# Bias seeded into PSUM ahead of the convolution matmuls, first rounding product moved to GpSimd

## Chip, cores and metric

One core of a Trainium2 chip runs the whole program. The metric is the device time of one execution in microseconds; every time below is of that kind. Lower is better.

## What is computed

The input x has 128 sequences of 64 rows of 128 numbers. Four residual blocks follow each other, each on a layer-normalised x:

```
x = x + xattn0(layernorm(x), ctx)        # stage A: gelu(x ctx^T) * (x ctx^T), times ctx
x = x + ffn0(layernorm(x))               # stage B, the convolution stage
x = x + xattn1(layernorm(x), ctx)        # stage C: 16 heads, rope, alibi, softmax
x = x + ffn1(layernorm(x))               # stage D
```

The change lies in stage B. Its function, cut to what matters:

```python
def act_quant(x):
    scale = 127.0 / jnp.clip(jnp.max(jnp.abs(x), axis=-1, keepdims=True), 1e-05)
    return jnp.clip(jnp.round(x * scale), -128, 127) / scale
def weight_quant(w):
    scale = 1.0 / jnp.clip(jnp.mean(jnp.abs(w)), 1e-05)
    return jnp.clip(jnp.round(w * scale), -1, 1) / scale
h = bit_linear(x, w1)                    # act_quant(x) @ weight_quant(w1)^T, 128 -> 512
h = depthwise_conv1d(h) + conv_b         # 3 taps along the 64 rows, one filter for each of 512
h = silu(h)
return bit_linear(h, w2)                 # 512 -> 128
```

## The kernel before, in words

x stays in SBUF as 64 tiles of 128 rows (two sequences each), in 16 groups of G = 4 tiles. The four stages run one after the other over the 16 groups. Every engine has its own queue, written out by hand as one `body(i, c)` for each stage and engine; `run_stages` calls it for i = -2 to 17 and puts the middle iterations into a hardware loop. A body works on group i and, ahead of it, on groups i + 1 and i + 2; engines meet only at semaphores, and within an engine the order of the calls in the body is the order of execution.

In stage B the depthwise convolution is folded into the first weight: for each tap there is a matrix convT (ternary weight times tap, split into a high and a low f16 part). The quantised input is split into a high and a low f16 part too (vhl), transposed by TensorE, and copied by ScalarE (ACT) into vT once for each tap, shifted by a row. A hidden tile of 128 rows by 512 is then nine matmuls (three taps, by high-high, low-high, high-low) into one PSUM bank, HBANK = (1, 2, 6, 7) for t = 0 to 3.

One iteration i of stage B, engine by engine, in the order of the queues:

- TensorE (PE), for t = 0 to 3: `hidden(i, t)` with the nine matmuls (L932) and a tenth, of the bias in a 33-row operand, high part in row 0 and low part in row 32 (L935); `mm2`, the second linear layer of an earlier tile (L955); `tr_back`, the transposes of an earlier quantised hidden tile (L946). Behind t = 2 stands `front(i + 1)`, the eight transposes of vhl (L918), which wait for POOL's subtraction.
- ACT, for t = 0 to 3: at t = 3 two of the three tap copies of group i + 1 (L727); `act(i, t)`, Silu from PSUM to h (L738); at t = 3 the third tap copy; `back` of an earlier tile (L744); at t = 3 `ln_apply(i + 2)`, four activations that make the normalised n (L698).
- DVE: `add_out(i - 2)` (L451); `in_abs(i + 1)`, the absolute row maximum of n (L397); `scale_in(i + 1)`, nabs = maximum / 127 and its reciprocal qs (L402, L404); `quant_in(i + 1)`: vq = n * qs + MAGIC for four tiles (L415), vq = (vq - MAGIC) * nabs (L419), and its f16 high part (L423); `hid(i, 0)`, `hid(i, 1)`: the row maximum of a hidden tile and its scale (L428, L434, L436); the layer-norm sums of group i + 2 (L343 to L359); `hid(i, 2)`, `hid(i, 3)`.
- POOL (GpSimd): `low(i + 1)`, the low part vq - high (L562); `quant(i, 0)`, `quant(i, 1)`: hr = hinv * scale (L578) and hq = h * hs + HALF_MAGIC (L579); `power(i + 2)`, the inverse standard deviation (L546, L548); `quant(i, 2)`, `quant(i, 3)`.
- SP only issues DMAs. Stage B has none in its loop.

Stage D has the same shape without a convolution: there POOL makes the quantised input itself, from a small product (L568) and four scalings of 128x128 with f16 results (L570).

Of the kernel before, what the change touches and what calls it, by code (L numbers as in the profile page):

```python
# [16 lines left out]
ALU = mybir.AluOpType  # L17
# [3 lines left out]
P = 128  # L21
NB, SEQ, D = 128, 64, 128
HID = 512
HEADS, HD = 16, 8
TILES = NB * SEQ // P
G = 4
# [63 lines left out]
def program(nc, x, ctx_, w1a, conv_w, conv_b, w2a, w1b, w2b, tab, pads, out, stages="ABCD"):  # L90
    es = ExitStack()

    def sb(name, shape, dt=F32):
        return es.enter_context(nc.sbuf_tensor(name, shape, dt))

    def sem(name):
        return es.enter_context(nc.semaphore(name))
# [5 lines left out]
    with es:  # L103
# [19 lines left out]
        cbs = sb("cbs", [1, HID])  # L123
        cbl = sb("cbl", [1, HID], F16)
        bias33 = sb("bias33", [33, HID], F16)
        wk = sb("wk", [P, 2, 3, CH, D], F16)
        convT = sb("convT", [P, 2, 3, HID], F16)
        wT = sb("wT", [P, 3, HID], F16)
# [53 lines left out]
        bias_in, sets = sem("bias_in"), sem("sets")  # L182
        w_abs, w_tot, w_dve, w_ready = sem("w_abs"), sem("w_tot"), sem("w_dve"), sem("w_ready")
        w_tr, w_ev = sem("w_tr"), sem("w_ev")
        out_sem = sem("out_sem")


# [17 lines left out]
        for s in "BD":  # L205
            f[s] = {k: sem(f"{k}_{s}") for k in
                    ("q_chain", "v_hi", "front", "front_tr", "front_T", "hid", "hid_act", "h_chain", "h_scale", "h_q",
                     "h_tr", "h_T", "o_done", "in_scale")}

        c_ctx = [sem(f"c_ctx{c}") for c in range(CBUF)]  # L210
        c_rope, c_qr, c_kr = sem("c_rope"), sem("c_qr"), sem("c_kr")
# [73 lines left out]
        def _(v):  # L285
# [102 lines left out]
            def ffn(s):  # L388
                w = f[s]
                lag = BACK_LAG  # L390
                m1 = 0 if s == "B" else 2
                qc = 5 if s == "B" else 3

                def in_abs(i, p):

                    v.wait_ge(n_ready[s], i + 1)
                    V.tensor_reduce(nabs[:, :], n[:, p, :, :], AX.X, ALU.max, apply_absolute_value=True).then_inc(w["q_chain"], 1)  # L397

                def scale_in(i, p):

                    v.wait_ge(w["q_chain"], qc * i + 1)
                    V.tensor_scalar(nabs[:, :], nabs[:, :], 1e-5, 1.0 / 127.0, ALU.max, ALU.mult).then_inc(w["q_chain"], 1)  # L402
                    v.wait_ge(w["q_chain"], qc * i + 2)
                    V.reciprocal(qs[:, :], nabs[:, :]).then_inc(w["q_chain"], 1)  # L404
                    if s == "D":
                        V.tensor_scalar(rsc[:, p, :], nabs[:, :], wscale[:, m1:m1 + 1], None, ALU.mult).then_inc(w["in_scale"], 1)

                def quant_in(i, p):

                    if s == "D":  # L410
                        return
                    v.wait_ge(w["q_chain"], qc * i + 3)
                    wait(v, w["front_tr"], i)
                    for t in range(G):
                        o = V.tensor_scalar(vq[:, t, :], n[:, p, t, :], qs[:, t:t + 1], MAGIC, ALU.mult, ALU.add)  # L415
                    o.then_inc(w["q_chain"], 1)
                    v.wait_ge(w["q_chain"], qc * i + 4)
                    for t in range(G):
                        o = V.tensor_scalar(vq[:, t, :], vq[:, t, :], MAGIC, nabs[:, t:t + 1], ALU.subtract, ALU.mult)  # L419
                    o.then_inc(w["q_chain"], 1)  # L420
                    v.wait_ge(w["q_chain"], qc * i + 5)

                    V.tensor_copy(vhl[:, 0, :, :], vq[:, :, :]).then_inc(w["v_hi"], 1)  # L423

                def hid_max(i, t):

                    v.wait_ge(w["hid_act"], G * i + t + 1)
                    V.tensor_reduce(habs[:, t:t + 1], h[:, t, :], AX.X, ALU.max, apply_absolute_value=True).then_inc(w["h_chain"], 1)  # L428

                def hid_scale(i, t, tiles):  # L430

                    done = (tiles + 1) * ((G // tiles) * i + t // tiles)
                    v.wait_ge(w["h_chain"], done + tiles)
                    V.tensor_scalar(hinv[:, t:t + tiles], habs[:, t:t + tiles], 1e-5, 1.0 / 127.0, ALU.max, ALU.mult).then_inc(w["h_chain"], 1)  # L434
                    v.wait_ge(w["h_chain"], done + tiles + 1)
                    V.reciprocal(hs[:, t:t + tiles], hinv[:, t:t + tiles]).then_inc(w["h_scale"], tiles)  # L436

                def hid(i, t):

                    hid_max(i, t)  # L440
                    if s not in PAIRED:
                        hid_scale(i, t, 1)
                    elif t % 2:
                        hid_scale(i, t - 1, 2)

                def add_out(i, p):

                    v.wait_ge(w["o_done"], i + 1)
                    for t in range(G):
                        xt = xt_(i, t)  # L450
                        o = V.scalar_tensor_tensor(xt, ps[:, 4 + p, t * D:(t + 1) * D], hr[:, G * p + t:G * p + t + 1], xt, ALU.mult, ALU.add)  # L451
                    o.then_inc(x_done[s], 1)

                def body(i, c):
                    p = c % 2
                    if there(i - 2):
                        add_out(i - 2, p)
                    if there(i + 1):
                        in_abs(i + 1, 1 - p)
                        scale_in(i + 1, 1 - p)  # L460
                        quant_in(i + 1, 1 - p)
                    if there(i):
                        hid(i, 0)
                    if there(i):
                        hid(i, 1)
                    if there(i + 2):
                        ln_stats(s, i + 2)
                    if there(i):
                        hid(i, 2)
                    if there(i):  # L470
                        hid(i, 3)

                return body
# [64 lines left out]
        def _(g):  # L538
# [15 lines left out]
            def ffn(s):  # L554
                w = f[s]
                lag = BACK_LAG
                m2 = 1 if s == "B" else 3

                def low(i):

                    g.wait_ge(w["v_hi"], i + 1)
                    POOL.tensor_tensor(vhl[:, 1, :, :], vq[:, :, :], vhl[:, 0, :, :], ALU.subtract).then_inc(w["front"], 1)  # L562
# [18 lines left out]
                def body(i, c):  # L581
                    p = c % 2
                    if there(i + 1):
                        if s == "B":
                            low(i + 1)
                        else:
                            quant_in(i + 1, 1 - p)
                    if there(i):
                        quant(i, 0, p)
                    if there(i):  # L590
                        quant(i, 1, p)
                    if there(i + 2):
                        power(s, i + 2)
                    if there(i):
                        quant(i, 2, p)
                        quant(i, 3, p)
# [88 lines left out]
        def _(a):  # L685
# [28 lines left out]
            def ffn(s):  # L714
# [18 lines left out]
                def act(i, t, p):  # L733
# [5 lines left out]
                    else:  # L739
                        S.activation(h[:, t, :], ps[:, HBANK[t], :], ACT.Gelu, scale=rsc[:, p, t:t + 1]).then_inc(w["hid_act"], 1)  # L740

                def back(T, k):
                    a.wait_ge(w["h_tr"], T + 1)
                    S.activation(hqT[:, k, :, :], bank16(3)[:, k * HID:(k + 1) * HID].rearrange("p (c q) -> p c q", c=CH), ACT.Copy, bias=-HALF_MAGIC).then_inc(w["h_T"], 1)  # L744

                def body(i, c):
                    p = c % 2
                    for t in range(G):
# [7 lines left out]
                            front(i + 1, 1 - p, 2)  # L756
                        if there(later(i, t, -lag)[0]):
                            back(T - lag, (t - lag) % 2)
                        if t == 3 and there(i + 2):

                            ln_apply(s, i + 2, p)
# [69 lines left out]
            def weight_evac():  # L831
# [6 lines left out]
                a.wait_ge(zeros, 5)  # L838
                a.wait_ge(slots_in, 2 * 2 * G * 16)

            bodies = {s: a_body if s == "A" else c_stage() if s == "C" else ffn(s) for s in stages}
            run_stages(a, bodies, lambda s: stage_start(a, s), {16: weight_evac})


        @block.tensor
        def _(t_):
# [28 lines left out]
            def weights_there():  # L875
                t_.wait_ge(w_ev, 1)
                t_.wait_ge(bias_in, 16)

            def a_body(i, c):
                p = c % 2  # L880
# [26 lines left out]
            def ffn(s):  # L907
# [13 lines left out]
                def hidden(i, t, p):  # L921
# [2 lines left out]
                    wait(t_, w["hid_act"], T - 3)  # L924
                    if s == "B":

                        first_mm = True
                        for tap in range(3):
                            if t == 0:
                                t_.wait_ge(w["front_T"], 3 * i + tap + 1)  # L930
                            for vh, wh in ((0, 0), (1, 0), (0, 1)):
                                T_.matmul(hid, vT[:, p, tap, vh, 2 * t:2 * t + 2, :].rearrange("p b q -> p (b q)"), convT[:, wh, tap, :],  # L932
                                          start=first_mm, stop=False)
                                first_mm = False
                        T_.matmul(hid, ones33[:, :], bias33[:, :], start=False, stop=True).then_inc(w["hid"], 1)  # L935
                    else:
                        if t == 0:
                            t_.wait_ge(w["front_T"], i + 1)
# [186 lines left out]
```

## Time and profile before

| | us |
|---|---|
| median of 3 runs | 711.88 (711.21 to 713.86) |
| the profiled execution, its own time | 714.51 |
| span of the profiled execution | 712.7 |
| busy PE, DVE, ACT, POOL over the span | 573.4, 570.3, 505.1, 426.0 |
| mean granted TensorE clock | 0.883 of full |

The profile is of one execution on the chip. The busy time of an engine is the time that its instructions were running; a matmul's record is longer than its slot in the pipeline, so the records of TensorE overlap, and slots are read from the starts. Stage B fills the stretch from about 98 to 292 us.

### The profile page before, as it was taken

The page shows a single profiled execution, that of the slowest core. Times are in us where ns is not written, and L with a number is a line of the kernel's source. Part 1 is how long each engine was busy: PE and PEld are TensorE (multiplying, and loading weights), DVE is VectorE, ACT ScalarE, POOL GpSimd, SP SyncE. Part 2 cuts the span into 40 slices and gives each one's busy share as a digit, 9 for nine tenths or more (in the row PEclk, how much of TensorE's full clock was granted, in tenths as well). Part 3 has the DMA queues.
Part 4 walks back from the last instruction along what each step waited for, and adds up shares of the span by engine and source line. Part 5 has one row for each costly group of instructions (what it writes and reads, how often), then busy time and mean ns, then how long its engine had stood idle before and what let it go on. Part 6 is the DMA issues. An engine that isn't in the chain of part 4 may idle for free. (4 is left out here: it accounts for less than half of the span.)

```text
span 712.7 us, 21703 instructions
## 1 busy us (share of the span) xinstructions
PE 573.4 (80%) x7334; PEld 408.2 (57%) x7334; DVE 570.3 (80%) x2027; ACT 505.1 (71%) x844; POOL 426.0 (60%) x682
## 2 busy tenths in 40 slices
PE   3467759999999998579999898899998656666665
PEld 2466624444444444368888787798887634444443
DVE  5889857788888886469999799879997668788884
ACT  4256566777777776578888588778885377777775
POOL 5223215454535455788888587868871267777774
PEclk9789969999999999869999899979998857776667
DMA  9812120000000000000000010000000001111101
GB/s 268 269 45 74 30 60 1 1 2 1 0 0 0 0 0 1 16 17 17 18 17 21 15 32 17 18 17 4 2 3 3 1 1 31 31 35 33 35 29 45
DMA packets 33165, 21.59 MB, mean 30 GB/s; under 512 B 1730, under 2 KB 30914, under 8 KB 33091
## 3 DMA queue, kind: packets, MB, share of 16 engines
q1 hardware_dynamic: 31216, 19.50, 9.4%
q10 hardware_dynamic: 1874, 1.06, 0.5%
q8 instruction: 52, 0.85, 0.5%
q14 instruction: 23, 0.18, 0.1%
HBM read 16.36 MB, written 4.19 MB: 29 GB/s over the span
## 5 line engine op out<-in xcount | busy, mean ns | idle before, releaser
L698 ACT ACTIVATE n<-X,nbias,rstd 128x128 f32 (+1 forms) x256 | 105.3, 485 | 57.4 <-POOL nbias L548 57.2
L932 PE MATMUL ps<-convT,vT 128*128 128x512 f16 x576 | 137.0, 383 | 1.3 <-ACT vT L727 1.3
L1038 PE MATMUL ps<-vx,pT 128*128 128x96 f32 x1024 | 136.1, 289 | 0.0
L1038 PEld LDWEIGHTS ps<-vx,pT 128*128 128x128 f32 x1024 | 125.5, 200 | 2.7
L428 DVE TENSOR_REDUCE habs<-h 128x1 f32<-128x512 f32 x128 | 85.8, 680 | 26.7 <-ACT h L738 20.3
L546 POOL TENSOR_TENSOR rstd<-veps,mhalf 128x4 f32<-128x4 f32 x64 | 64.7, 1012 | 70.2 <-DVE veps L359 60.2
L955 PE MATMUL ps<-wT,hqT 128*128 128x128 f16 x512 | 60.2, 251 | 53.2 <-ACT hqT L744 53.2
L579 POOL TENSOR_SCALAR hq<-h,hs 128x512 f16<-128x512 f32 x128 | 88.6, 692 | 10.1
L801 ACT COPY qqT<-ps 128x1024 f16<-128x1024 f16 (+1 forms) x66 | 65.0, 984 | 38.2 <-PE ps L980 36.7
L744 ACT ACTIVATE hqT<-ps 128x512 f16<-128x512 f16 x128 | 76.1, 594 | 19.6 <-PE ps L946 17.0
L955 PEld LDWEIGHTS ps<-wT,hqT 128*128 128x128 f16 x512 | 34.6, 109 | 94.9 <-ACT hqT L744 78.8
L932 PEld LDWEIGHTS ps<-convT,vT 128*128 128x128 f16 x576 | 52.8, 98 | 57.7 <-ACT vT L727 5.2
L488 DVE TENSOR_REDUCE qp<-ps 128x16 f16<-128x1024 f32 x64 | 78.2, 1221 | 1.6 <-PE ps L1010 1.6
L738 ACT ACTIVATE h<-ps,wscale 128x512 f32<-128x512 f32 x64 | 43.9, 685 | 46.4 <-PE ps L935 46.4
L480 DVE TENSOR_SCALAR kbd<-ps,tables 128x512 f16<-128x512 f16 x128 | 56.1, 480 | 22.9 <-PE ps L980 21.4
L806 ACT ACTIVATE pT<-ps 128x1024 f32<-128x1024 f32 x64 | 65.8, 1029 | 1.2 <-PE ps L1027 1.2
L343 DVE BATCH_NORM_STATS2 stats<-X 128x6 f32 (+1 forms) x256 | 57.6, 282 | 10.0 <-DMA X<-in_x 6.6
L562 POOL TENSOR_TENSOR vhl<-vq,vhl 128x512 f16<-128x512 f32 x16 | 18.5, 1154 | 75.9 <-DVE vhl L423 75.9
L503 DVE TENSOR_TENSOR O<-ps,rden 64x64 f32<-64x64 f32 x256 | 56.9, 222 | 5.8
L946 PE MATMUL ps<-pad,hq 128*128 128x128 f16 x512 | 60.3, 251 | 0.3 <-POOL hq L579 0.3
L634 POOL TENSOR_TENSOR X<-X,O 128x512 f32 (+1 forms) x16 | 20.3, 1269 | 47.5 <-DVE O L503 47.5
L980 PE MATMUL ps<-pad,kp 128*128 128x128 f16 x256 | 26.8, 232 | 27.0 <-DVE qp L488 10.3
(105 smaller groups left out, 1153.0 us busy)
## 6 DMA issues: line engine op xcount, KB each, us to landing
ctxb<-in_ctx SPq DMA_DIRECT2D x32, 256.0 KB, 2.9
out<-X SPq DMA_DIRECT2D x16, 256.0 KB, 2.3
wall<-in_L_ffn_w ACTq DMA_DIRECT2D x4, 256.0 KB
qp<-in_operand_pads SPq DMA_DIRECT2D x8, 128.0 KB, 4.3
kp<-in_operand_pads SPq DMA_DIRECT2D x8, 128.0 KB, 3.3
X<-in_x SPq DMA_DIRECT2D x1, 512.0 KB, 4.9
tables<-in_rope_tables SPq DMA_DIRECT2D x1, 321.0 KB, 5.3
pad<-in_operand_pads SPq DMA_DIRECT2D x1, 288.0 KB, 16.7
```

What stands on the lines that cost most here:

```text
L428: V.tensor_reduce(habs[:, t:t + 1], h[:, t, :], AX.X, ALU.max, apply_absolute_value=True).then_inc(w["h_chain"], 1)
L488: V.tensor_reduce(qp[:, p, t, :, 28].rearrange("p (r f x) -> p f r x", f=2, x=2), ps[:, 0:2, :].rearrange("p f (r x j) -> p f r x j", x=2, ...
L546: POOL.tensor_tensor(rstd[:, :], veps[:, :], mhalf[:, :], ALU.pow).then_inc(rstd_ready[s], 1)
L579: POOL.tensor_scalar(hq[:, t, :], h[:, t, :], hs[:, t:t + 1], HALF_MAGIC, ALU.mult, ALU.add).then_inc(w["h_q"], 1)
L698: o = S.activation(n[:, p, t, :], xt_(i, t), ACT.Identity, bias=nbias[:, t:t + 1], scale=rstd[:, t:t + 1])
L744: S.activation(hqT[:, k, :, :], bank16(3)[:, k * HID:(k + 1) * HID].rearrange("p (c q) -> p c q", c=CH), ACT.Copy, bias=-HALF_MAGIC).then_ ...
L801: S.copy(qqT[:, k, lo:hi, :, :].rearrange("p a r q -> p (a r q)"), bank16(5)[:, lo * HID:hi * HID]).then_inc(c_qqT, 1)
L806: S.activation(pT[:, k, :].rearrange("p (g q) -> p g q", g=2), ps[:, 2:4, :], ACT.Exp).then_inc(c_exp, 1)
L932: T_.matmul(hid, vT[:, p, tap, vh, 2 * t:2 * t + 2, :].rearrange("p b q -> p (b q)"), convT[:, wh, tap, :], start=first_mm, stop=False)
L946: o = T_.transpose(bank16(3)[:, (k * CH + c) * P:(k * CH + c + 1) * P], hq[:, t, c * P:(c + 1) * P], ident16)
L955: o = T_.matmul(ps[:, 4 + p, t * D:(t + 1) * D], hqT[:, k, c, :], wt2[:, c * P:(c + 1) * P], start=(c == 0), stop=(c == CH - 1))
L1038: o = T_.matmul(ps[:, 6 + k, q * VW:q * VW + AVN], pT[:, k, at:at + P], vx[:, p, t, q * VW:q * VW + AVN], start=True, stop=True)
```

## The change

The bias matmul behind the nine convolution matmuls is dropped. Instead the f32 bias is held in SBUF as biasb, 128x512 (the bias product, read back from PSUM once at the stage's start), and is copied into each PSUM bank when its hidden tile has been read: by ACT for t = 0 and 2, behind `back`, and by DVE for t = 1 and 3, behind the tile's scale. The nine matmuls then accumulate on it (start=False); TensorE waits for the copy of its bank. The first group's banks are filled by four bias matmuls. And the first product of the input's quantisation (n * qs + MAGIC) moves from DVE to POOL, with a small product on qs ahead of it. DVE does the first hidden tile's maximum and scale before it waits for that product; POOL does `quant(i, 0)` between the product and `low(i + 1)`.

```diff
@@ DVE, ffn
-                qc = 5 if s == "B" else 3
+                qc = 3
...
-                    V.reciprocal(qs[:, :], nabs[:, :]).then_inc(w["q_chain"], 1)
-                    if s == "D":
+                    o = V.reciprocal(qs[:, :], nabs[:, :])
+                    if s == "B":
+                        o.then_inc(w["in_scale"], 1)
+                    else:
+                        o.then_inc(w["q_chain"], 1)
                         V.tensor_scalar(rsc[:, p, :], nabs[:, :], wscale[:, m1:m1 + 1], None, ALU.mult).then_inc(w["in_scale"], 1)
 
-                def quant_in(i, p):
-
-                    if s == "D":
-                        return
-                    v.wait_ge(w["q_chain"], qc * i + 3)
+                def dequant_in(i):
+
+                    v.wait_ge(w["v_q"], i + 1)
                     wait(v, w["front_tr"], i)
-                    for t in range(G):
-                        o = V.tensor_scalar(vq[:, t, :], n[:, p, t, :], qs[:, t:t + 1], MAGIC, ALU.mult, ALU.add)
-                    o.then_inc(w["q_chain"], 1)
-                    v.wait_ge(w["q_chain"], qc * i + 4)
                     for t in range(G):
                         o = V.tensor_scalar(vq[:, t, :], vq[:, t, :], MAGIC, nabs[:, t:t + 1], ALU.subtract, ALU.mult)
                     o.then_inc(w["q_chain"], 1)
-                    v.wait_ge(w["q_chain"], qc * i + 5)
+                    v.wait_ge(w["q_chain"], qc * i + 3)
 
                     V.tensor_copy(vhl[:, 0, :, :], vq[:, :, :]).then_inc(w["v_hi"], 1)
...
+                def seed(i, t):
+
+                    V.tensor_copy(ps[:, HBANK[t], :], biasb[:, :]).then_inc(seed_v, 1)
...
                     if s not in PAIRED:
                         hid_scale(i, t, 1)
+                        if t % 2 and there(i + 1):
+                            seed(i, t)
...
                         in_abs(i + 1, 1 - p)
                         scale_in(i + 1, 1 - p)
-                        quant_in(i + 1, 1 - p)
                     if there(i):
                         hid(i, 0)
+                    if s == "B" and there(i + 1):
+                        dequant_in(i + 1)
                     if there(i):
                         hid(i, 1)
@@ POOL, ffn
+                def quant_v(i, p):
+
+                    g.wait_ge(w["in_scale"], i + 1)
+                    POOL.tensor_tensor(spare2[:, :], qs[:, 0:1], qs[:, 0:1], ALU.mult)
+                    for t in range(G):
+                        o = POOL.tensor_scalar(vq[:, t, :], n[:, p, t, :], qs[:, t:t + 1], MAGIC, ALU.mult, ALU.add)
+                    o.then_inc(w["v_q"], 1)
...
                         if s == "B":
-                            low(i + 1)
+                            quant_v(i + 1, 1 - p)
                         else:
                             quant_in(i + 1, 1 - p)
                     if there(i):
                         quant(i, 0, p)
+                    if s == "B" and there(i + 1):
+                        low(i + 1)
                     if there(i):
                         quant(i, 1, p)
@@ ACT, ffn and the stage's start
+                def seed(T, t):
+                    a.wait_ge(w["hid_act"], T + 1)
+                    S.copy(ps[:, HBANK[t], :], biasb[:, :]).then_inc(seed_a, 1)
...
                             back(T - lag, (t - lag) % 2)
+                        if s == "B" and t % 2 == 0 and there(i) and there(i + 1):
+                            seed(T, t)
...
+            def bias_evac():
+
+                a.wait_ge(bias_mm, 1)
+                S.copy(biasb[:, :], ps[:, HBANK[0], :]).then_inc(w_ev, 1)
...
-            run_stages(a, bodies, lambda s: stage_start(a, s), {16: weight_evac})
+            run_stages(a, bodies, lambda s: stage_start(a, s), {16: weight_evac, 17: bias_evac})
@@ TensorE, the stage's start and hidden
                 t_.wait_ge(w_ev, 1)
                 t_.wait_ge(bias_in, 16)
+                for t in range(G):
+                    o = T_.matmul(ps[:, HBANK[t], :], ones33[:, :], bias33[:, :], start=True, stop=True)
+                o.then_inc(bias_mm, 1)
...
-                        first_mm = True
+                        wait(t_, seed_v if t % 2 else seed_a, 2 * (i - 1) + t // 2 + 1)
                         for tap in range(3):
                             if t == 0:
                                 t_.wait_ge(w["front_T"], 3 * i + tap + 1)
                             for vh, wh in ((0, 0), (1, 0), (0, 1)):
-                                T_.matmul(hid, vT[:, p, tap, vh, 2 * t:2 * t + 2, :].rearrange("p b q -> p (b q)"), convT[:, wh, tap, :],
-                                          start=first_mm, stop=False)
-                                first_mm = False
-                        T_.matmul(hid, ones33[:, :], bias33[:, :], start=False, stop=True).then_inc(w["hid"], 1)
+                                o = T_.matmul(hid, vT[:, p, tap, vh, 2 * t:2 * t + 2, :].rearrange("p b q -> p (b q)"), convT[:, wh, tap, :],
+                                              start=False, stop=(tap, wh) == (2, 1), skip_group_check=True)
+                        o.then_inc(w["hid"], 1)
```

## Rows read from the trace of the kernel before

**Rows 1.** Busy time by stretch, one iteration: us, busy of each engine, clock, DMA.

```profile
185.70:197.40 11.70, 11.70 (x81) 5.72 (x80) 9.67 (x41) 8.80 (x16) 5.81 (x12) 1.00 0.00 0
```

**Rows 2.** Groups of instructions, 100 to 290 us: names, shapes, count, busy, mean ns, idle before.

```profile
L935 PE MATMUL ps<-bias,ones 33*128 33x512 f16 x64 | 25.0, 390 | 0.0
```

**Rows 3.** Instructions in order of time, one iteration: start, us, engine, line, tiles.

```profile
191.84 0.49 PEld L918 LDWEIGHTS ps<-pad,vhl 128*128 128x128 f16 x8
...
192.34 2.10 PE L932 MATMUL ps<-convT,vT 128*128 128x512 f16 x9
...
194.38 0.39 PE L935 MATMUL ps<-bias,ones 33*128 33x512 f16 x1
...
195.52 0.69 DVE L428 TENSOR_REDUCE habs<-h 128x1 f32<-128x512 f32 x1 [0.70 <-ACT h L738]
...
196.56 1.13 DVE L451 SCALAR_TENSOR_TENSOR X<-ps,hr,X 128x128 f32 x4
...
196.75 1.64 ACT L698 ACTIVATE n<-X,nbias,rstd 128x128 f32 x4
...
198.43 0.69 DVE L397 TENSOR_REDUCE nabs<-n 128x4 f32<-128x512 f32 x1 [0.74 <-ACT n L698]
...
199.35 0.18 DVE L404 RECIPROCAL qs<-nabs 128x4 f32<-128x4 f32 x1
199.56 0.88 DVE L415 TENSOR_SCALAR vq<-n,qs 128x128 f32<-128x128 f32 x4
...
200.47 0.87 DVE L419 TENSOR_SCALAR vq<-vq,nabs 128x128 f32<-128x128 f32 x4
...
201.38 0.43 DVE L423 CAST vhl<-vq 128x512 f16<-128x512 f32 x1
...
201.89 1.15 POOL L562 TENSOR_TENSOR vhl<-vq,vhl 128x512 f16<-128x512 f32 x1 [4.26 <-DVE vhl L423]
...
203.54 0.49 PEld L918 LDWEIGHTS ps<-pad,vhl 128*128 128x128 f16 x8
```

**Rows 4.** Instructions of L369 and L709 (stage A): count, ns min/median/max, first and last start.

```profile
L369 DVE COPY nT<-ps x16: 691/692/693, 11.5 to 84.7; 128x512 f32<-128x512 f32 x16
...
L709 ACT COPY cT<-ps x16: 562/586/586, 10.2 to 83.9; 128x512 f32<-128x512 f32 x16
```

**Rows 5.** Waits, 125 to 265 us: us in total, times, longest.

```profile
ACT h L738 <- PE ps L935: 34.8, 36, 1.6
```

**Rows 6.** In order of time, stage D, POOL's quantisation of the input and what follows.

```profile
607.89 0.19 POOL L568 TENSOR_TENSOR spare<-qs 128x1 f32<-128x1 f32 x1 [1.15 <-DVE rsc L406]
...
608.16 1.71 POOL L570 TENSOR_SCALAR vhl<-n,qs 128x128 f16<-128x128 f32 x4
...
609.96 0.19 POOL L578 TENSOR_TENSOR hr<-hinv,wscale 128x1 f32<-128x1 f32 x1
...
610.22 0.69 POOL L579 TENSOR_SCALAR hq<-h,hs 128x512 f16<-128x512 f32 x1
```

**Rows 7.** In order of time, end of stage C, and the instructions of L402.

```profile
565.27 1.26 POOL L634 TENSOR_TENSOR X<-X,O 128x512 f32<-128x512 f32 x1 [6.91 <-DVE O L503]
565.94 0.62 DVE L402 TENSOR_SCALAR nabs<-nabs 128x4 f32<-128x4 f32 x1
...
L402 DVE TENSOR_SCALAR nabs<-nabs x32: 170/170/616, 94.3 to 693.2; 128x4 f32<-128x4 f32 x32
```

**Rows 8.** In order of time, the transposes of group 1 and of group 15.

```profile
109.95 0.45 PEld L918 LDWEIGHTS ps<-pad,vhl 128*128 128x128 f16 x8 [0.23 <-issue]
...
273.77 0.49 PEld L918 LDWEIGHTS ps<-pad,vhl 128*128 128x128 f16 x8
```

**Rows 9.** Busy time by stretch: us, PE, PEld, DVE, ACT, POOL, granted clock, DMA.

```profile
292.00:294.00 2.00, 0.81 (x12) 0.65 (x13) 0.77 (x3) 1.04 (x2) 1.84 (x3) 1.00 0.00 0
...
604.80:607.60 2.80, 0.00 (x0) 0.00 (x0) 1.63 (x6) 2.69 (x7) 1.70 (x4) 0.92 0.31 89
607.60:609.00 1.40, 1.34 (x9) 0.88 (x9) 1.39 (x4) 0.84 (x3) 0.94 (x3) 0.50 0.04 10
```

More of the change, by code:

```diff
@@ L125, in program @@
         bias33 = sb("bias33", [33, HID], F16)
+        biasb = sb("biasb", [P, HID])
         wk = sb("wk", [P, 2, 3, CH, D], F16)
@@ L184, in program @@
         w_tr, w_ev = sem("w_tr"), sem("w_ev")
+        bias_mm, seed_a, seed_v = sem("bias_mm"), sem("seed_a"), sem("seed_v")
         out_sem = sem("out_sem")
@@ L207, in program @@
                     ("q_chain", "v_hi", "front", "front_tr", "front_T", "hid", "hid_act", "h_chain", "h_scale", "h_q",
-                     "h_tr", "h_T", "o_done", "in_scale")}
+                     "h_tr", "h_T", "o_done", "in_scale", "v_q")}
         c_ctx = [sem(f"c_ctx{c}") for c in range(CBUF)]
```

## The prediction, made before the changed kernel was run

> **What bounds the kernel now.** I read the busy time by stretch first, then the groups of the convolution stage, then its waits, and last one iteration in order of time. In a steady iteration of the stage TensorE is busy all of its 11.70 us at full clock, while DVE is busy 9.67, ACT 8.80 and POOL 5.81 us [rows 1]. So the stage goes at TensorE's pace, and whatever shortens TensorE's queue shortens it, as long as nothing else takes over. The bias matmul appears 64 times in the stage [rows 2]. The order of time shows what comes next: the transposes of the convolution's operand (L918) start at 191.84 and again at 203.54, one period of 11.70. What feeds them, the POOL subtraction of L562, starts at 201.89 and takes 1.15, so it ends at 203.04 [rows 3]. It arrives only 0.50 us before TensorE asks. That is the whole slack of a loop that runs once per iteration: transposes, last hidden tile, its activation, the normalised input (L698, written behind that activation on ACT), its maximum (L397), scale, quantisation in two steps and a cast, subtraction, the next transposes. Its natural length is 11.70 - 0.50 = 11.20 us.
>
> **Removing the bias matmul.** The nine convolution matmuls start at 192.34 and end 2.10 later, at 194.44; the bias matmul ends at 194.77 [rows 3]. One slot of this size is (194.38 - 192.34) / 9 = 0.23 us, and an activation that waits for its tile is released 0.33 us sooner. Four tiles would give TensorE a period of about 11.70 - 4 x 0.23 = 10.8 us. That is the most the change can bring: 16 x 0.9 = 14 us.
>
> **Seeds.** Two copies per iteration go to ACT, two to DVE, and each writes 128x512 f32 into PSUM. No row shows an f32 write of that kind from SBUF. The nearest are the same size out of PSUM: 692 ns on DVE, 586 ns on ACT [rows 4]. The lower bound is DVE's fast form, the cast of 512 elements in 0.43 us [rows 3], the upper bound 0.8; I take 0.65 on DVE and 0.55 on ACT, by the copies, since one side is PSUM in both. ACT has to be given 1.1 us; it now waits for the bias matmul 34.8 us in twelve iterations [rows 5], 2.9 us in each, so the two fit, and the one ahead of L727's copies stands in time in which TensorE's transposes are awaited. DVE loses four quantisation products (the first step, 199.56 to 200.44, is gone, 0.9 us) and gets two seeds, 1.3 us: 9.67 + 0.4 = 10.1 of its period. Where a seed stands matters more: the one behind the fourth maximum delays adding the output and the next in_abs. The fourth maximum starts at 195.52, the output's addition behind it at 196.56 and takes 1.13, to 197.69 [rows 3]; 0.65 for the seed makes 198.34, and L397 started at 198.43, when ACT was done. With everything 0.3 earlier it stays level with L397: free, but with nothing left over; a seed of 0.8 would put 0.15 into the loop. TensorE's new waits on seeds come a full iteration late and cost nothing.
>
> **The quantisation product on POOL.** This is in the loop. In order, from the start of the transposes:
> - to L397: 198.43 - 191.84 = 6.59, less 0.3 for the bias matmul ahead of the last activation: 6.29.
> - maximum, scale and reciprocal: 199.35 + 0.18 - 198.43 = 1.10, so 7.39.
> - DVE to POOL: 0.08, as from the cast's end (201.38 + 0.43 = 201.81) to 201.89: 7.47.
> - the small product and four scalings on POOL. The last stage runs nearly the same five instructions: 607.89 to 608.16 + 1.71 = 609.87, 1.98 us [rows 6]. They write f16 and the new ones f32; I keep 1.98 and put 1.7 to 2.2 around it. 9.45.
> - POOL to DVE 0.08, then the second step and cast, 200.47 to 201.81, 1.34: 10.87. The first hidden maximum now stands ahead on DVE, but begins at 7.4 and needs about 1.04 with its scale (195.52 to 196.56), so it is done a microsecond before POOL is.
> - 0.08 and the subtraction, 1.15, and 0.05 to TensorE: 12.15.
>
> That is 0.45 us above the present 11.70, and 1.35 above the TensorE-bound 10.8: moving 0.9 us off DVE puts 2.1 us (product and handover) on the path.
>
> **What the product's neighbours cost.** The second step on DVE used to run while POOL was idle, waiting for the cast. Now POOL has `quant(i, 0)` directly behind the product: 0.19 (hr) from 0.09 us after it, and the 0.69 us hq 0.26 later [rows 6]. Both lie on top of the second step and cast, and the subtraction has to come behind hq on POOL's queue. The trace has one place where a DVE tensor_scalar from SBUF to SBUF of this kind meets a long POOL instruction: L402 takes 170 ns in its median and 616 ns once, when it started at 565.94 while POOL's addition ran from 565.27 to 566.53; it ended at 566.56, 0.03 behind [rows 7]. So I charge the loop with hq, 0.69, nearly whole: 0.65. The bounds are 0 (no blocking) and 0.88 (hr and hq both in full). The order does not matter: whichever goes first, both must be over before the subtraction.
>
> The Trainium skill, page SBUF — State Buffer, section "Who interferes with whom", says that a copy, cast or tensor_scalar of VectorE in a two-port mode and a GpSimd instruction lock each other out for whole instructions. By that rule the period is 12.8; without it 12.15. The trace agrees, in the one row named.
>
> **The sum.** Period 12.15 + 0.65 = 12.8, 1.1 above now. The transposes from 109.95 to 273.77 are 14 periods [rows 8]: 14 x 1.1 = +15.4. The first two passes (operands 0 and 1) go through the same added steps at the stage's start, partly behind weight copies and the first, slower matmuls: between 0 and 3 us, I take 2. Four more matmuls and a copy of the bias at the stage's start are about 4 x 0.4 + 0.6, beside that pass and inside the 2. Behind the last transposes five tiles without bias follow at TensorE's pace: 5 x 0.23 = -1.1. Together +16.3. The profiled execution has 712.7 us of span and its own time is 714.51, so it would become 730.8; the median of the runs shown is 2.6 lower, 711.88, and I predict from it: **728.2 us**.
>
> **Rivals.**
> - No blocking: P = 12.15, 14 x 0.45 = 6.3, + 1.5 - 1.1 = +6.7, 718.6 us. For it: only one row shows the collision, on a tiny operation against a two-input addition. Against: that row is exact to 0.03 us.
> - TensorE stays the bound and the kernel is faster. This needs a loop under 11.70, so the added 2.1 us (product with handover) would have to be below 1.6 without blocking; at 10.8 it would be 711.88 - 14 to -12, some 699 us. The place is the POOL product: if it takes well under 1 us. Against it are 1.98 us measured for the same chain. In between, at 11.6 to 11.8, lies no change, 712 us.
> - The clock. The wait ahead of the transposes would be 12.8 - 10.8 = 2.0 us in each iteration. In the last stage TensorE was idle from 604.80 to 607.60 and had 0.50 of the clock in the 1.4 us behind; at 292 to 294, busy 0.81 of 2.00, it kept 1.00 [rows 9]. The new iteration stands between. If it fell (from 2.4 to 1.2 GHz) for one tile of each iteration, whose slots double, the last hidden tile would take 2 us more in the loop: 14 x 2 = +28, 756 us.
> - DVE becomes the bound: 10.1 of 12.8, it does not.
>
> **How the numbers follow.** Blocking as computed: 0.57. No blocking: 0.20. Clock: 0.07. Faster: 0.08. No change: 0.08. A measurement of this kernel can tell 0.5%, 3.6 us, from nothing. Faster by over 0.5%: 0.08; within: 0.09 (a little of the no-blocking case ends there); slower: 0.83. For the likeliest case the product (1.7 to 2.2), hq's share (0.4 to 0.88) and the start (0 to 3) give 722 to 735. The range must take in no blocking too, and at the top a late seed: 715.5 to 737, which leaves out the clock, the faster case and most of no change.
>
> **What would show it.** Right: TensorE waits for POOL (L562's operand) ahead of its transposes in every iteration, about 2 us; the period between them is 12.8; the POOL product takes about 2 us from the reciprocal's end; some of the DVE second steps or the cast are 0.5 us longer than the 0.28 and 0.43 of now, ending when hq ends; ACT's and DVE's seeds release nobody. Wrong: no wait ahead of the transposes, a period near 10.8, or all four second steps at their old length (then 12.15), or granted clock below 1.00 inside the stage, or TensorE waiting for a seed.

## The result, and the profile after

The changed kernel takes 727.5 us (median of 4 runs, 726.53 to 728.56), the kernel before 712.19 on the same chip: ratio 1.0213, 95% interval 1.0186 to 1.0240. It is 15.3 us slower; 16.3 was forecast. The profiled execution has 726.5 us of span against 712.7, 13.8 more. So the sum came out near, but several of its terms did not: the loop's was too large by 9.8 us, and effects that the sum did not hold gave most of that back. The order of time shows the first part.

One iteration of the changed kernel in order of time (start, us, engine, line, tiles; L948 are the transposes, L399 the maximum, L570 the product on POOL, L418 and L422 the second step and cast, L576 the subtraction, L431 a seed):

```profile
185.41 0.45 PEld L948 LDWEIGHTS ps<-pad,vhl 128*128 128x128 f16 x8 [1.95 <-issue]
...
189.73 0.68 DVE L431 COPY ps<-biasb 128x512 f32<-128x512 f32 x1
...
191.65 0.69 DVE L399 TENSOR_REDUCE nabs<-n 128x4 f32<-128x512 f32 x1 [0.22 <-ACT n L714]
...
192.57 0.18 DVE L406 RECIPROCAL qs<-nabs 128x4 f32<-128x4 f32 x1
...
192.84 0.20 POOL L568 TENSOR_TENSOR spare<-qs 128x1 f32<-128x1 f32 x1 [1.98 <-DVE qs L406]
...
193.00 1.42 POOL L570 TENSOR_SCALAR vq<-n,qs 128x128 f32<-128x128 f32 x4
...
194.39 0.19 POOL L592 TENSOR_TENSOR hr<-hinv,wscale 128x1 f32<-128x1 f32 x1
194.46 1.23 DVE L418 TENSOR_SCALAR vq<-vq,nabs 128x128 f32<-128x128 f32 x4 [0.70 <-POOL vq L570]
194.66 0.76 POOL L593 TENSOR_SCALAR hq<-h,hs 128x512 f16<-128x512 f32 x1
...
195.72 0.43 DVE L422 CAST vhl<-vq 128x512 f16<-128x512 f32 x1
...
196.23 1.15 POOL L576 TENSOR_TENSOR vhl<-vq,vhl 128x512 f16<-128x512 f32 x1 [0.81 <-DVE vhl L422]
...
197.51 0.45 PEld L948 LDWEIGHTS ps<-pad,vhl 128*128 128x128 f16 x8 [1.94 <-issue]
197.52 0.62 PE L948 MATMUL ps<-pad,vhl 128*128 128x128 f16 x8 [1.77 <-POOL vhl L576]
```

Against [rows 3] read the last line first: TensorE now sits idle 1.77 us ahead of its transposes, until POOL's subtraction is there; before it found the operand waiting. The period is 197.51 - 185.41 = 12.10 us, for 11.70. The loop in the steps of the prediction: 6.24 to the maximum, 1.10 to the end of the reciprocal, 0.09 to POOL, 1.58 for the small product and the four scalings (192.84 to 194.42), 0.04 to DVE, 1.69 for second step and cast (194.46 to 196.15), 0.08, 1.15, and 0.13 to TensorE: 12.10. The second step's four instructions take 1.23 us, 0.87 in [rows 3]. The lengthening sits in one of the four, the third, 0.64 us where the others take 0.28:

```profile
194.86 0.64 DVE L418 TENSOR_SCALAR vq<-vq,nabs 128x128 f32<-128x128 f32 x1
```

It ends at 195.50, 0.08 behind POOL's hq (L593, 194.66 + 0.76 = 195.42). DVE waits 0.22 us for ACT ahead of L399 although the seed stands in front of the output's addition: the seed costs the loop nothing.

The same iteration by busy time, with [rows 1] beside it (us, PE, PEld, DVE, ACT, POOL, granted clock):

```profile
185.41:197.51 12.10, 10.32 (x76) 5.59 (x76) 10.11 (x38) 9.82 (x17) 7.46 (x17) 1.00 0.00 0
```

TensorE needs 10.32 us of each 12.10; it is no longer the bound, and nor is any other engine. The waits of twelve and a half such iterations (125 to 275 us; total, times, longest) name the loop's stations, and no seed is among what anybody waits for:

```profile
POOL spare L568 <- DVE qs L406: 23.7, 12, 2.0
PEld ps L948 <- issue: 23.3, 12, 1.9
PE ps L948 <- POOL vhl L576: 23.0, 13, 1.8
...
DVE vq L418 <- POOL vq L570: 8.7, 12, 0.8
```

**Where 13.8 us went.** The transposes of group 1 start at 109.95 before [rows 8] and at 111.47 now; those of group 15 at 273.77 and 282.14 (starts read from the order of time):

```profile
111.47 0.62 PE L948 MATMUL ps<-pad,vhl 128*128 128x128 f16 x8 [1.99 <-POOL vhl L576]
111.92 3.54 PE L962 MATMUL ps<-convT,vT 128*128 128x512 f16 x9
...
282.14 0.62 PE L948 MATMUL ps<-pad,vhl 128*128 128x128 f16 x8 [1.70 <-POOL vhl L576]
...
293.26 3.79 PE L962 MATMUL ps<-convT,vT 128*128 128x512 f16 x9
```

- The stage's start: +1.5. One trace does not tell this from chance: in a later execution of the kernel before, with nothing changed up to there, these transposes start at 108.50, 1.45 earlier than at 109.95.
- 14 periods: 170.7 for 163.8, +6.9. Of this 14 x 0.40 = 5.6 is the loop. The rest, 1.3, is the second line: one hidden tile took 3.54 us for 2.10, because the granted clock fell to half once, behind the first wait of 1.99 us. By stretch, granted clock third from the end:

```profile
113.40:115.50 2.10, 2.10 (x8) 0.85 (x7) 0.76 (x3) 0.64 (x1) 1.94 (x4) 0.50 0.00 0
```

- The stage's end: one tile at half clock again (3.79 us, behind a wait of 3.2; granted clock 0.56 to 0.63), and so +1.2 from group 15 to stage C's first transposes.
- Stage C, whose text the change does not touch: +4.0. Stage D: +0.3.

Stage C was in nobody's sum. The lines of its row maxima (count, ns min/median/max, first and last start) give 251.6 us before (303.0 to 554.7) and, after, 255.6. Before:

```profile
L488 DVE TENSOR_REDUCE qp<-ps x64: 1218/1221/1232, 303.0 to 554.7; 128x16 f16<-128x1024 f32 x64
```

and after:

```profile
L494 DVE TENSOR_REDUCE qp<-ps x64: 1218/1221/1232, 312.6 to 568.2; 128x16 f16<-128x1024 f32 x64
```

By iteration (every fourth start of that line) the difference sits mostly in two places: the two first iterations, 17.0 and 15.4 for 16.0 and 14.5, in which the granted clock was 0.50 and 0.96 for 0.56 and 1.00, and the sixth and tenth, 19.0 and 18.6 for 16.9 and 17.0. Others agree within 0.4 us, but for the eleventh (17.4 for 17.9) and the last, counted to its fourth maximum (12.2 for 14.0). The first two and the last differ in this way between other executions too, and no run explains them: the last takes 12.1 to 14.0 us in the nine traces, in no order by kernel. The sixth and the tenth make 3.7 us. The sixth and tenth are those in which the hardware loop has jumped back, since it holds four iterations. There TensorE idles for "issue", nothing that the profile shows. Kernel before, TensorE in order of time:

```profile
395.65 0.59 PE L980 MATMUL ps<-pad,kp 128*128 128x128 f16 x4 [2.78 <-issue]
```

and the changed kernel, the same place:

```profile
407.47 0.58 PE L1009 MATMUL ps<-pad,kp 128*128 128x128 f16 x4 [3.22 <-issue]
...
410.08 0.53 PE L1039 MATMUL ps<-kbd,qqT 64*64 64x128 f16 x10 [1.67 <-issue]
```

A second gap of 1.67 us has come in. The experiments had to tell the two halves of the change apart, then the blocking, and then this.

### The profile page after: what moved, and what is told of

It is laid out like the page before. It is cut to its first block and busy times, and to the rows that moved or that the text cites. A ratio compares the mean times of both kernels' runs of the same rounds, so it can differ in the third digit from the quotient of the medians.

```text
span 726.5 us, 21693 instructions
## 1 busy us (share of the span) xinstructions
PE 555.3 (76%) x7274; PEld 406.1 (56%) x7274; DVE 578.3 (80%) x1993; ACT 521.0 (72%) x875; POOL 453.3 (62%) x762
## 5 line engine op out<-in xcount | busy, mean ns | idle before, releaser
L962 PE MATMUL ps<-convT,vT 128*128 128x512 f16 x576 | 141.2, 390 | 1.2 <-ACT vT L743 1.2
L593 POOL TENSOR_SCALAR hq<-h,hs 128x512 f16<-128x512 f32 x128 | 90.2, 705 | 10.0
L984 PEld LDWEIGHTS ps<-wT,hqT 128*128 128x128 f16 x512 | 37.9, 108 | 100.3 <-ACT hqT L764 89.0
L743 ACT COPY vT<-ps 128x1008 f16<-128x1008 f16 (+1 forms) x48 | 46.4, 1004 | 17.9 <-PE ps L948 17.9
## 6 DMA issues: line engine op xcount, KB each, us to landing
pad<-in_operand_pads SPq DMA_DIRECT2D x1, 288.0 KB, 16.7
```

The lines of the kernel that those rows point to most:

```text
L593: POOL.tensor_scalar(hq[:, t, :], h[:, t, :], hs[:, t:t + 1], HALF_MAGIC, ALU.mult, ALU.add).then_inc(w["h_q"], 1)
L962: o = T_.matmul(hid, vT[:, p, tap, vh, 2 * t:2 * t + 2, :].rearrange("p b q -> p (b q)"), convT[:, wh, tap, :], start=False, stop=(tap, wh ...
L984: o = T_.matmul(ps[:, 4 + p, t * D:(t + 1) * D], hqT[:, k, c, :], wt2[:, c * P:(c + 1) * P], start=(c == 0), stop=(c == CH - 1))
```

## The experiments

The first four were run on one chip, on which the kernel before had a median of 715.58 us; ratios are to that.

**Seeds alone.** The changed kernel with the product back on DVE and the old order of DVE and POOL.

```diff
-                qc = 3
+                qc = 5 if s == "B" else 3
...
                         scale_in(i + 1, 1 - p)
+                        quant_in(i + 1, 1 - p)
                     if there(i):
                         hid(i, 0)
-                    if s == "B" and there(i + 1):
-                        dequant_in(i + 1)
...
-                            quant_v(i + 1, 1 - p)
+                            low(i + 1)
```

> Seeds kept, the product back on DVE in its old place. Loop theory: without the POOL product the loop is 11.20 - 0.3 = 10.9 us, TensorE's own need 10.8, so the period of the transposes falls from 11.70 to 10.9 or 11.0 and the kernel gains 14 x 0.75 = 10 us against before: 702. DVE keeps the product and has the seeds as well, 11.0 of 10.9: if DVE becomes the bound the period is 11.1 to 11.3 (704 to 707). Seed theory (the seeds are what costs): as slow as the changed kernel, 727.

Measured: 711.89 us, ratio 0.9954 (0.9929 to 0.9980). The period is 10.98, as the loop theory had it, and TensorE still waits for the subtraction. Its order of time, one period (187.60 - 176.61 = 10.99 here):

```profile
176.61 0.62 PE L949 MATMUL ps<-pad,vhl 128*128 128x128 f16 x8 [0.66 <-POOL vhl L579]
...
187.60 0.62 PE L949 MATMUL ps<-pad,vhl 128*128 128x128 f16 x8 [0.66 <-POOL vhl L579]
```

So the seeds make stage B faster, by 9.4 us up to group 15, and the loop is the bound even without the POOL product. The time fell by 3.7 only, though: the way from group 15 to stage C's first transposes took 0.9 us more (26.7 for 25.8), and stage C took 255.3 us between first and last row maximum, for 251.6. The forecast of 702 missed by what had not been in it.

**Product alone.** The bias matmul kept, no seeds.

```diff
-                        wait(t_, seed_v if t % 2 else seed_a, 2 * (i - 1) + t // 2 + 1)
+                        first_mm = True
...
+                        T_.matmul(hid, ones33[:, :], bias33[:, :], start=False, stop=True).then_inc(w["hid"], 1)
...
-                        if t % 2 and there(i + 1):
-                            seed(i, t)
...
-                        if s == "B" and t % 2 == 0 and there(i) and there(i + 1):
-                            seed(T, t)
```

> Bias matmul kept, no seeds, the product on POOL as in the change. Loop theory: the changed kernel's period 12.10 plus the 0.3 us of the bias matmul ahead of the last activation, 12.4; 14 x 0.7 = +10 against before, and about 2 at the start: 724, with more at the stage's end if the clock falls there too, up to 729. Seed theory: 712, as before.

Measured: 728.64 us, ratio 1.0183 (1.0140 to 1.0226). Period 12.40, exactly the forecast (TensorE in order of time):

```profile
198.57 0.62 PE L941 MATMUL ps<-pad,vhl 128*128 128x128 f16 x8 [0.53 <-POOL vhl L574]
...
210.97 0.62 PE L941 MATMUL ps<-pad,vhl 128*128 128x128 f16 x8 [0.52 <-POOL vhl L574]
```

The product costs 0.70 us per period by itself (12.40 - 11.70), and taking the bias matmul away gives 0.30 of it back. Here stage C lasts 252.7 us by the same line. So of the two halves only the seeds come with the longer stage C.

**No POOL work beside the second step.** POOL subtracts ahead of `quant(i, 0)`.

```diff
                             quant_v(i + 1, 1 - p)
+                            low(i + 1)
...
                         quant(i, 0, p)
-                    if s == "B" and there(i + 1):
-                        low(i + 1)
```

> The changed kernel, but POOL does the subtraction ahead of quant(i, 0), so that no POOL work stands beside DVE's second step and cast. Blocking theory: the second step falls from 1.23 to 0.87 us for its four instructions, the period from 12.10 to 11.74, and the kernel from 727.5 to 722. No blocking (the 1.23 has another cause): period 12.10 and 727 stay.

Measured: 721.35 us, ratio 1.0101 (1.0061 to 1.0141); period 11.75. The groups of the second step (count, busy, mean ns, idle before), changed kernel first:

```profile
L418 DVE TENSOR_SCALAR vq<-vq,nabs 128x128 f32<-128x128 f32 x60 | 18.0, 364 | 10.2 <-POOL vq L570 10.2
```

and this kernel:

```profile
L418 DVE TENSOR_SCALAR vq<-vq,nabs 128x128 f32<-128x128 f32 x60 | 13.1, 281 | 10.2 <-POOL vq L570 10.2
```

It is the same line, the same data and the same wait ahead of it. In the order of time the four take 0.88 us again, for 1.23; 0.35 went away with the POOL instruction beside it, and the period fell by 0.35. POOL's subtraction was not waiting for hq in the changed kernel (it idles 0.81 us for DVE's cast), so the new order gains nothing else. The blocking is shown. It costs half of hq, not all of it: only one of DVE's four instructions is held. Why not more of hq's time falls on DVE, no run shows.

**Two more products on POOL.** They write a tile that nobody reads; nothing of the computation is left out.

```diff
+                    for t in range(2):
+                        POOL.tensor_scalar(spare3[:, t, :], n[:, p, t, :], qs[:, t:t + 1], MAGIC, ALU.mult, ALU.add)
                     for t in range(G):
                         o = POOL.tensor_scalar(vq[:, t, :], n[:, p, t, :], qs[:, t:t + 1], MAGIC, ALU.mult, ALU.add)
```

> The changed kernel with two more products of 128x128 on POOL ahead of the four, into a tile that nobody reads. Each stands 0.35 us apart in the changed kernel. Loop theory: all of it in the loop, period 12.10 + 0.70 = 12.8, 14 x 0.7 = +10, 737. Theory of a bound elsewhere: less than half of that.

Measured: 750.55 us, ratio 1.0503 (1.0464 to 1.0542). The loop theory's period is there, 12.80, but only in every second iteration: from 137.52 on the transposes come 14.47 and 12.80 us apart in turn. Its TensorE in order of time shows what the long ones hold:

```profile
192.07 0.91 PE L951 MATMUL ps<-pad,vhl 128*128 128x128 f16 x8 [2.45 <-POOL vhl L579]
192.77 3.53 PE L965 MATMUL ps<-convT,vT 128*128 128x512 f16 x9
...
206.54 0.62 PE L951 MATMUL ps<-pad,vhl 128*128 128x128 f16 x8 [2.48 <-POOL vhl L579]
207.00 2.11 PE L965 MATMUL ps<-convT,vT 128*128 128x512 f16 x9
```

and the stretches behind the two waits (granted clock 0.54 and 1.00):

```profile
192.07:194.00 1.93, 1.93 (x11) 1.16 (x12) 1.86 (x13) 0.98 (x2) 0.83 (x3) 0.54 0.00 0
206.54:208.60 2.06, 2.06 (x16) 1.24 (x17) 1.99 (x13) 1.40 (x2) 0.97 (x3) 1.00 0.00 0
```

The waits are alike, 2.45 and 2.48 us, but behind one of them the tile runs in 3.53 us and behind the other in 2.11. So the clock rival, set aside for the change, is what happens 0.7 us further on, and it costs 1.67 us each time, not the 2 reckoned. In the changed kernel it happened once in fourteen periods, behind the one wait of 1.99; its waits of 1.70 to 1.78 did not do it. The forecast of 737 missed by it.

**Stage C's code at its old place.** All kernels with seeds have fewer instructions for TensorE ahead of stage C: in the compiled programs its loop begins at instruction 2716 with seeds, 2747 without; the instructions of stage C for TensorE are the same. The traces divide by this number. A second gap behind the jump back, of 1.60 to 2.27 us, stands at both jumps in all four kernels whose loop begins at 2716 (the changed one, seeds alone, no POOL work beside the second step, two more products), where the sixth and tenth iterations take 18.6 to 19.3 us. It stands in neither of the two at 2747 so far (the kernel before, product alone), where they take 16.7 to 17.0. The next three kernels were run on one chip, kernel before 715.03 us.

```diff
+            def between(s):
+                if s == "C":
+                    for _ in range(62):
+                        t_.wait_ge(tab_in, 16)
+                stage_start(t_, s)
+
-            run_stages(t_, bodies, lambda s: stage_start(t_, s),
+            run_stages(t_, bodies, between,
```

> The changed kernel with 62 waits that are long satisfied (31 instructions) on TensorE between stages B and C, so that stage C's code on TensorE begins at the same instruction number as in the kernel before (2747; it is 2716 in the changed one). Code-position theory: the 1.9 us extra in iterations 6 and 10 of stage C (the first behind each jump back of the loop) goes away, stage C from the first transposes to the last values product falls from 267 to 263 or 264 us, and the time from 727.5 to 724. Rival, that the memory layout, the seeds or chance make stage C longer: 267 and 727 stay.

Measured: 724.92 us, ratio 1.0136 (1.0099 to 1.0173), where the changed kernel has 1.0213. Stage C by its row maxima:

```profile
L494 DVE TENSOR_REDUCE qp<-ps x64: 1219/1222/1234, 314.2 to 565.5; 128x16 f16<-128x1024 f32 x64
```

251.3 us for 255.6, and iterations 6 and 10 (the sixth and the tenth) take 16.7 and 16.5. TensorE in order of time at the first jump back has one gap, as the kernel before:

```profile
407.69 0.38 PE L1009 MATMUL ps<-pad,kp 128*128 128x128 f16 x4 [2.75 <-issue]
```

The idle waits are not free. They stand between stage C's first and second transposes, ahead of the first row maximum, so that the measure by row maxima leaves them out. TensorE in order of time:

```profile
312.75 0.58 PE L1009 MATMUL ps<-pad,kp 128*128 128x128 f16 x4 [2.66 <-issue]
```

In the changed kernel this gap is 0.88 us: the waits cost 1.8 us there. Even so they made the kernel faster. Layout in memory and seeds are those of the changed kernel, so neither is the cause.

**Seeds alone, code at its old place** (the same edit on the first experiment).

> Seeds only (product on DVE), with the same 31 instructions. Code-position theory: stage C falls from 267.3 to 264, and the time from 3.7 us under the kernel before to 7 under it (ratio 0.990). Rival: ratio 0.995 stays.

Measured: 705.38 us, ratio 0.9880 (0.9839 to 0.9921), the fastest kernel of the study and faster than both given ones. Stage C by the same line: 246.5 us, for 255.3. Of these 8.8 us the place explains 4.6, in iterations 6 and 10 (16.7 and 16.4 for 18.9 and 18.8). The rest stands in the eleventh (14.6 for 18.2) and the last, and no run explains it; the profiled execution was the quickest of its kernel, 700.76 us for a median of 705.38. The medians themselves differ by 0.74% of 715 us, 5.3 us, with the 1.8 of the waits in it.

**The kernel before with the same instructions.**

> The kernel before with the same 31 instructions more, so stage C's code begins at 2778, a place not tried yet. If the 31 instructions cost something in themselves, the time rises by that, with stage C's later iterations as before (they stand in a stretch in which TensorE idles 4.1 us, so 0 to 1 us is expected). If the place alone matters, iterations 6 and 10 may take either 16.9 or 18.8 us; no theory here says which.

Measured: 718.44 us, ratio 1.0052 (1.0029 to 1.0076). Stage C's iterations 6 and 10 take 18.2 and 17.4 us, for 16.9 and 17.0. At the first jump back, TensorE in order of time:

```profile
400.02 0.59 PE L980 MATMUL ps<-pad,kp 128*128 128x128 f16 x4 [4.13 <-issue]
```

So a kernel without seeds gets longer iterations behind the jumps as well, when its code begins elsewhere: +1.7 us in the two. None of the three kernels with moved code has the second gap; here the first is longer. The other half of the 3.4 us are the waits themselves: at stage C's second transposes the gap is 2.70 us, for 0.87 in the kernel before. The expectation of 0 to 1 us for them was too low; what it took for idle time of TensorE, 4.1 us, stands ahead of the first transposes and not where the waits are. What TensorE does in the gaps, and why 31 instructions of place decide over the second, no row says. The Trainium skill, page Runtime: NRT & Kernel Launch, section "Instruction fetch mechanics", says that TensorE's instruction memory has room for 2048 instructions and is refilled in blocks of 256, and that a taken branch whose target lies outside the window held has to wait for a fetch. Stage C's loop is 2278 instructions long in the compiled program, and a gap of 2.49 to 4.13 us stands at both jumps back in every kernel here. Stage B's loop has 698 (682 with seeds), and its period of 12.10 us is the same across its jumps. That agrees; that the fetch is the cause is argued, not shown.

## Why the prediction was right, and where it was not

**The mechanism: right.** That the stage goes over from TensorE's pace to a loop through POOL's product is shown by the waits, by the product alone (+0.70 per period) and by two further products (+0.70). Of the signs that it named for being right, the blocked second step came weaker (one instruction 0.36 us longer, not 0.5). Of its signs for being wrong one came, once: a granted clock below 1.00 inside the stage, for one tile. That the seeds are covered is shown too: 0.68 us on DVE (0.65 was taken), 0.60 on ACT (0.55), nobody waits for them, and seeds alone bring stage B to 10.98.

**The bias matmul in the loop, 0.3: right**, 12.40 to 12.10.

**TensorE's own need, 10.8: mis-sized.** It is 10.32, so each bias matmul took (11.70 - 10.32) / 4 = 0.34 us and not the 0.23 of a slot. By the product alone, in which TensorE waits as well and is busy 11.88 us of its 12.40, it is 0.39. The row to read was the release of the activation, 0.33, not the spacing of the convolution's matmuls. It changed nothing, as TensorE was no longer the bound.

**The product on POOL, 1.98: mis-sized**, 1.58. The rows of stage D were of the same instructions with f16 results into another tile. Here the four took 1.42 us, for 1.71, though one alone is no shorter (377 ns for 373): they start 0.35 us apart, for 0.45, and the first followed the small product 0.16 behind, for 0.27. The bounds of 1.7 to 2.2 did not hold it. That the result's type makes the difference is likely, but no run has it alone.

**Blocking, 0.65: right in kind, mis-sized**, 0.36. Together the two make the period 12.10, where 12.8 was forecast: 14 x 0.7 = 9.8 us less than the sum said. By its period alone the changed kernel looks like the no-blocking rival's 12.15, but for another reason: blocking is there, and the product is shorter by the same amount. Without blocking it would be 11.75.

**The stage's start, +2: 1.5. The stage's end, -1.1: +1.2**, since a wait of 3.2 us there let the clock fall for a tile.

**Stage C, and the clock for one tile: not in the sum.** +4.0 and +1.3 us. With the end of the stage they made up 7.6 of the 9.8 us that the loop fell short. That 728.2 came so close to 727.5 is luck. Of the 13.8 us between the two profiled executions, the loop and the start are 14 x 0.4 + 1.5 = 7.1; 3.7 are the place of stage C's code, shown by moving it; 1.3 stand in a tile at half clock, and 1.2 at the stage's end with another such tile; the rest of stage C and stage D, 0.6, is not explained. The medians, 15.3 apart, add 1.5 that no trace places.

## What to carry to other kernels

Before an instruction is moved off a busy engine, follow the loop that it is in: here DVE was relieved of 0.9 us that it had to spare and the path got 1.6 and a handover. An operation on DVE of the kind that runs faster from SBUF to SBUF should have no POOL work beside it where it is on the path; the order of two calls on POOL was worth 0.35 us per iteration. And when a stage that nobody touched changes its time, look at the jumps of its loops before looking for contention.

## What was not expected of the hardware

- A matmul with a 33-row operand between matmuls with 128 rows cost 0.34 to 0.39 us, one of the same 512 columns in the row 0.23.
- POOL's scaling of 128x128 came every 0.35 us from f32 to f32 (1.42 for four) and every 0.45 to f16 (1.71 for four), in records of 377 and 373 ns.
- Thirty-one idle instructions on TensorE, which cost 1.8 us themselves, moved the whole time by -0.7% in two kernels and by +0.5% in a third.
- In stage C's loop of 2278 instructions TensorE stood 2.49 to 4.13 us at each jump back, and 1.60 to 2.27 us once more behind it where the loop began at instruction 2716.
- Waits of 2.45 to 2.48 us once per 12.8 to 14.5 us went with a granted clock of 0.54 behind every second one; in periods of 12.1 us one wait of 1.99 us went with 0.50, and behind the next fourteen, of 1.70 to 1.78 us, the clock stayed at 1.00.
